# A convolution and a mixture of experts on one core: a later wait, earlier loads and a fourth slot before the loop

### What is the reference?

```python
# x (8, 512, 1024), cond (8, 1024): 8 taps, w_router (8, 1024), w_experts (8, 1024, 1024), all float32
y = causal_depthwise_conv(x, cond) + b
logits = einsum("bsh,eh->bse", y, w_router)
idx = argmax(logits, -1)
all_out = einsum("bsh,efh->bsef", y, w_experts)
return x + take_along_axis(all_out, idx[..., None, None], axis=2)[:, :, 0, :]
```

### Which lines change?

- Three instead of four of the convolution's five bands are built on the chip; the fourth is loaded whole (1 MB), ahead of the fifth. Loads of x are reordered around them.
- In the first group, TensorE waits for the router's diagonals at the first turn and makes that turn before the fourth convolution. ScalarE's order follows.
- In VectorE's list of taps, the placing of group 1 moves up by one tap, the choice of group 2 by five.
- The leading expert's first four weight chunks are loaded before the first slots' rows of y.
- The third slot's rows of x have a buffer of their own (`x_third`), gathered early.
- Slot 3 is written out in front of the loops, which now begin at slot 4 (`LOOP`).
- The second part of the slot table is computed after slot 3's rows are prepared.

The diff, cut to its core:

```diff
-BUILT = 4
+BUILT = 3
...
+LOOP = FIRST + 1
+ROUNDS = -(-(MOST_SLOTS - LOOP) // RING)
+SLOTS = LOOP + ROUNDS * RING + 3
...
             load_pe(2)
-            load_dve(2)
+            load_bands(3)
             load_bands(4)
             load_pe(3)
+            load_dve(2)
             load_dve(3)
...
             sp.wait_ge(first_known, 1)
+            e = sp.value_load(one_i[0:1, 0:1], min_val=0, max_val=EXPERTS - 1)
+            sp.wait_ge(taps_done, TAPS_DONE[DVE_UNITS - 2])
+            load_lead(e, LEAD_ORDER[0])
+            sp.wait_ge(taps_done, TAPS_DONE[DVE_UNITS - 1])
+            for c in LEAD_ORDER[1:4]:
+                load_lead(e, c)
 
             sp.wait_ge(y_out[0], 2 * TPG * 16)
             sp.wait_ge(y_out[1], TPG * 16)
             load_first(0)
             load_first(1)
-            e = sp.value_load(one_i[0:1, 0:1], min_val=0, max_val=EXPERTS - 1)
-            sp.wait_ge(taps_done, TAPS_DONE[DVE_UNITS - 1])
-            for c in LEAD_ORDER:
-                if c == 0:
-
-                    sp.wait_ge(conv_mm, PE_UNITS)
+
+            sp.wait_ge(conv_mm, PE_UNITS)
+            for c in LEAD_ORDER[4:]:
                 load_lead(e, c)
...
             act.wait_ge(band_in, 16)
-            for c in range(1, BUILT, 2):
-                for i in range(CH):
-                    sp_ = spread_taps(c, i)
-                sp_.then_inc(bands_act, 1)
-                copy_conv(0, c // 2)
+            for i in range(CH):
+                sp_ = spread_taps(1, i)
+            sp_.then_inc(bands_act, 1)
+            copy_conv(0, 0)
             act.wait_ge(router_in, 16)
             for j in range(PHASES):
                 sp_ = spread_router(j)
             sp_.then_inc(router_ready, 1)
+            copy_conv(0, 1)
             for g in range(LAST):
                 copy_conv(g, 2)
-                copy_conv(g, 3)
-                copy_rows(g, 0)
                 if g == 0:
                     seed(2)
+                    copy_rows(g, 0)
+                    copy_conv(g, 3)
+                else:
+                    copy_conv(g, 3)
+                    copy_rows(g, 0)
                 copy_rows(g, 1)
...
+            high_y(LOOP, LOOP % RING)
+            load_y(act, slot_row(LOOP + 2), (LOOP + 2) % RING)
+            high_w(LOOP)
...
+            def residual_third():
+
+                dve.wait_ge(gemm_chunk, 3 * HC)
+                dve.wait_ge(third_got, 16)
+                V.tensor_tensor(x_third[:, :], out_ps[0], x_third[:, :], ALU.add).then_inc(res_done, 1)
...
             choose(1)
-            add_taps(4)
+            add_taps(3)
             place_rows(1)
-            add_taps(NEXT - 8)
-            add_taps(11)
+            add_taps(NEXT - 7)
+            add_taps(6)
             choose(2)
-            add_taps(3)
+            add_taps(2)
             place_rows(2)
             find_lead()
-            add_taps(NEXT - 14)
+            add_taps(NEXT - 8)
...
             slot_table(0, EARLY, first_table)
-            slot_table(EARLY, SLOTS, table_ready)
             turn_blocks(FIRST, FIRST % RING, FIRST // RING + 1)
             residual(1, 1, 1)
             low_y(FIRST, FIRST % RING)
             low_w(FIRST)
+            slot_table(EARLY, SLOTS, table_ready)
+            turn_blocks(LOOP, LOOP % RING, LOOP // RING + 1)
+            residual_third()
+            low_y(LOOP, LOOP % RING)
+            low_w(LOOP)
...
                     for k in range(RING):
-                        t = i * RING + (FIRST + k)
-                        r = (FIRST + k) % RING
-                        turn_blocks(t + 1, (r + 1) % RING, i + ((FIRST + k + 1) // RING + 1))
-                        residual(t - 1, (r + 1) % RING, i + ((FIRST + k - 1) // RING + 1))
-                        low_y(t + 1, (r + 1) % RING)
+                        t = i * RING + (LOOP + k)
+                        o = (LOOP + k + 1) % RING
+                        turn_blocks(t + 1, o, i + ((LOOP + k + 1) // RING + 1))
+
+                        residual(t - 1, o, i + 2)
+                        low_y(t + 1, o)
                         low_w(t + 1)
             with dve.If(last < full):
-                residual(last * RING + (FIRST + 1), (FIRST + 1) % RING, last + ((FIRST + 1) // RING + 1))
+                residual(last * RING + (LOOP + 1), (LOOP + 1) % RING, last + 3)
...
                 if g:
                     rank(g - 1)
+                    conv(g, 3)
+                    turn_and_logits(g, 0)
                 else:
                     pe.wait_ge(router_ready, 1)
-                conv(g, 3)
-                turn_and_logits(g, 0)
+                    turn_and_logits(g, 0)
+                    conv(g, 3)
                 turn_and_logits(g, 1)
...
             gemm(2, 0, True)
+            pe.wait_ge(first_table, 1)
+            gemm(FIRST, FIRST % RING, load_of(FIRST))
             pe.wait_ge(table_ready, 1)
...
             gather_x(0, ids_first[:, 0, 0:1])
             gather_x(1, ids_first[:, 1, 0:1])
+            gather_third()
             scatter_y(LAST)
...
                     for k in range(RING):
-                        t = i * RING + (FIRST + k)
-                        r = (FIRST + k) % RING
-                        o = (r + 1) % RING
+                        t = i * RING + (LOOP + k)
+                        o = (LOOP + k + 1) % RING
                         if k:
                             scatter(t - 1, o, idx[:, o:o + 1])
 
-                        pool.wait_ge(row_out[o], (i + ((FIRST + k - 1) // RING + 1)) * 16)
-                        take_ids(o, i + ((k + 1) // RING + 1), i * RING + (k + 2))
+                        pool.wait_ge(row_out[o], (i + 2) * 16)
+                        take_ids(o, i + 2, i * RING + (k + 3))
                         gather_x(o, idx[:, o:o + 1])
                         load_ids(t + 3, o)
                     with pool.If(i < full):
-                        scatter(i * RING + (FIRST + 1), (FIRST + 1) % RING, idx[:, (FIRST + 1) % RING:(FIRST + 1) % RING + 1])
+                        scatter(i * RING + (LOOP + 1), (LOOP + 1) % RING, idx[:, (LOOP + 1) % RING:(LOOP + 1) % RING + 1])
```

More of the change, by code:

```diff
@@ L99 @@
 RING = 2
-ROUNDS = -(-(MOST_SLOTS - FIRST) // RING)
-SLOTS = FIRST + ROUNDS * RING + 3
+LOOP = FIRST + 1
+ROUNDS = -(-(MOST_SLOTS - LOOP) // RING)
+SLOTS = LOOP + ROUNDS * RING + 3
 FILL = 8
@@ L238, in build @@
         router_w = over("router_w", [P, N_PE, SUB, EXPERTS], raw_at + 5 * KB)
-        cmp = over("cmp", [P, 3, SLOTS, EXPERTS], pre_at + 4 * GT)
+        cmp = over("cmp", [P, 3, SLOTS - EARLY, EXPERTS], pre_at + 4 * GT)
+        x_third = over("x_third", [P, H], pre_at + 2 * 4 * GT)
+        assert 3 * (SLOTS - EARLY) * EXPERTS <= GT
         cst = sb("cst", [P, N_CONST])
@@ L343, in build @@
         row_out = [sem(f"row_out{k}") for k in range(RING)]
+        third_got = sem("third_got")
+        third_out = sem("third_out")
         def load_y(queue, row, k):
@@ L598, in _ @@
                     for k in range(RING):
-                        t = i * RING + (FIRST + k)
-                        high_y(t + 1, (FIRST + k + 1) % RING)
-                        load_y(act, slot_row(t + 3), (FIRST + k + 1) % RING)
+                        t = i * RING + (LOOP + k)
+                        high_y(t + 1, (LOOP + k + 1) % RING)
+                        load_y(act, slot_row(t + 3), (LOOP + k + 1) % RING)
                         high_w(t + 1)
@@ L790, in slot_table @@
                 step(V.tensor_copy(load_i[:, :], load_f[:, :]))
-                step(V.tensor_scalar(one[:, 3:4], one[:, 2:3], -float(FIRST), None, ALU.add))
+                step(V.tensor_scalar(one[:, 3:4], one[:, 2:3], -float(LOOP), None, ALU.add))
                 step(V.tensor_scalar(one[:, 4:5], one[:, 3:4], -1.0, None, ALU.add))
@@ L1047, in _ @@
                 with pe.If(i < last + 1):
-                    gemm(i * RING + FIRST, FIRST % RING, load_of(i * RING + FIRST))
+                    gemm(i * RING + LOOP, LOOP % RING, load_of(i * RING + LOOP))
                     with pe.If(i < full):
-                        gemm(i * RING + (FIRST + 1), (FIRST + 1) % RING, load_of(i * RING + (FIRST + 1)))
+                        gemm(i * RING + (LOOP + 1), (LOOP + 1) % RING, load_of(i * RING + (LOOP + 1)))
         @block.gpsimd
@@ L1116, in scatter, with gather_third, scatter_third @@
                                      oob_is_err=False).then_inc(row_out[k], 16)
+            def gather_third():
+                pool.wait_ge(taps_done, TAPS_DONE[DVE_UNITS - 1])
+                pool.sem_inc(dma_allowed, 1)
+                G.indirect_dma_start(x_third[:, :], None, x_rows, at(ids_first[:, 2, 0:1]), bounds_check=last_token,
+                                     oob_is_err=False).then_inc(third_got, 16)
+            def scatter_third():
+                pool.wait_ge(res_done, 3)
+                pool.sem_inc(dma_allowed, 1)
```

(23 more changed lines are left out.)

### Where does the old version spend its time?

The page is one execution under the profiler, slowest core; times in us unless marked ns, Lnnn a source line. Parts: engine busy times, 40 slices in busy tenths (PEclk is TensorE's granted clock), DMA queues, the critical chain, the costliest instruction groups (busy, mean ns, idle before and its releaser), DMA issues.

```text
span 594.8 us, 10141 instructions
## 1 busy us (share of the span) xinstructions
PE 551.1 (93%) x3135; PEld 476.8 (80%) x3136; DVE 346.2 (58%) x402; ACT 196.9 (33%) x372; POOL 209.3 (35%) x219
## 2 busy tenths in 40 slices
PE   9699999979499959999989999999999999999990
PEld 7699999979398838888868888888888888888870
DVE  7989999596018853343886842438426723384830
ACT  7765665433257000100553410114105201151500
POOL 1400586744622752243222324322234033222331
PEclk9799999959799989999989999999999999999995
DMA  8334675805585639764899975458665964586452
GB/s 345 147 134 145 213 290 180 317 18 201 190 293 195 233 114 317 257 186 157 251 373 297 357 237 179 141 176 305 199 202 158 353 194 120 178 306 209 141 176 71
DMA packets 53894, 127.21 MB, mean 214 GB/s; under 512 B 7792, under 2 KB 28144, under 8 KB 53744
## 3 DMA queue, kind: packets, MB, share of 16 engines
q0 software_dynamic: 17440, 54.58, 26.0%
q1 hardware_dynamic: 15552, 53.25, 25.6%
q10 hardware_dynamic: 20880, 19.09, 11.7%
HBM read 91.24 MB, written 40.52 MB: 222 GB/s over the span
## 4 chain that ended last, share of the span: by engine, by line
PE 86%; issue 4%; ACT 4%; DVE 2%; ACTq 1%; POOL 0%; DVEq 0%; POOLq 0%
PE ps L1028 61%; PE ps L921 12%; PE ps L953 6%; PE ps L936 4%; PE ps L938 2%; ACT y_all L452 1%; ACT w_sb L493 1%; ACT bands L523 1%; PE ps L974 1%; ACT router_d L440 1%; ACTq L348 1%; DVE w_sb L801 0%; DVE y_cols L816 0%; ACT w_sb L498 0%; DVE x_row L829 0%
## 5 line engine op out<-in xcount | busy, mean ns | idle before, releaser
L1028 PE MATMUL ps<-w_sb,ys 128*128 128x512 f32 x1680 | 386.5, 392 | 8.9 <-issue 6.2
L1028 PEld LDWEIGHTS ps<-w_sb,ys 128*128 128x128 f32 x1680 | 317.6, 189 | 77.0 <-issue 7.8
L816 DVE STREAM_TRANSPOSE y_cols<-y_blk 128x1024 f32<-128x1024 f32 x36 | 44.8, 1243 | 159.7 <-PE ps L1028 136.0
L509 ACT CAST ys<-y_cols 128x1024 fp32r<-128x1024 f32 x36 | 37.9, 1053 | 270.8 <-DVE y_cols L816 239.3
L921 PE MATMUL ps<-x_all,bands 128*128 128x128 f32 x640 | 83.0, 288 | 13.1 <-issue 7.7
L921 PEld LDWEIGHTS ps<-x_all,bands 128*128 128x128 f32 x640 | 78.7, 202 | 15.3 <-issue 9.7
L643 DVE SCALAR_TENSOR_TENSOR y_pre<-x_all,cst,y_pre 128x1024 f32<-128x1024 f32 x72 | 87.1, 1278 | 2.8 <-ACT y_pre L463 2.7
L953 PE MATMUL ps<-cst,y_all 128*128 128x128 f32 x256 | 75.5, 301 | 4.3 <-issue 3.1
L801 DVE TENSOR_TENSOR w_sb<-w_raw,w_sb 128x1024 fp32r<-128x1024 f32 x56 | 64.2, 1218 | 19.8 <-ACT w_sb L493 19.8
L1125 POOL COPY idx<-idx_in_sb 128x1 int32<-128x1 int32 x33 | 11.2, 339 | 153.2 <-DMA out<-x_row,idx 135.3
L1115 POOL DMA_INDIRECT out<-x_row,idx x32 | 36.8, 1150 | 69.8 <-DVE x_row L829 62.0
(11 more groups left out here) (122 smaller groups left out, 237.7 us busy)
## 6 DMA issues: line engine op xcount, KB each, us to landing
w_raw<-experts SPq DMA_DIRECT2D x56, 512.0 KB, 7.2
y_blk<-y_sorted ACTq DMA_DIRECT2D x144, 128.0 KB
x_all<-x_t SPq DMA_DIRECT2D x32, 520.0 KB, 5.9
w_lead<-experts SPq DMA_DIRECT2D x8, 512.0 KB, 7.1
bands<-conv_full SPq DMA_DIRECT2D x1, 1024.0 KB, 10.2
y_blk<-y_sorted SPq DMA_DIRECT2D x8, 128.0 KB
idx_in_sb<-id_sorted POOLq DMA_DIRECT2D x35, 1.0 KB
x_row<-x_rows,idx POOLq DMA_INDIRECT x33
```

Source lines behind the costliest of these rows:

```text
L816: V.transpose(y_cols[k][:, :, :].rearrange("p m (t i) -> p t m i", t=4), y_blk[:, k, :, :, :]).then_inc(y_blocks, 1)
L1028: mm = nc.tensor.matmul(out_ps[k][:, f * HALF:(f + 1) * HALF], ys[:, a, k, c, :], w_sb[:, (b * HC + c) * H + f * HALF:(b * HC + c) * H + ( ...
```

### What were the times without the change?

| what | value |
|---|---|
| time, median of 3 | 598.03 us (597.96 to 598.49) |
| the profiled execution | 596.72 us, span 594.8 us |
| TensorE busy | 551.1 us (93%), mean granted clock 0.955 |
| VectorE busy | 346.2 us (58%) |
| ScalarE busy | 196.9 us (33%) |
| GpSimd busy | 209.3 us (35%) |
| chain that ended last | TensorE 86%, issue 4%, ScalarE 4%, VectorE 2% |

### What did the forecast say?

The prediction took TensorE, busy 93% of the span, to bound the kernel. 598.0 - 7 (start) - 4 (stall at 118 us) + 6.5 (end) = 593.5 us, range 586 to 601.

### Did it help?

The edit cost 0.61% of the run time.

The changed kernel takes 601.48 us, the median of ten executions (599.76 to 603.11), beside 597.93 us for the kernel before (ten executions on the same chip, 596.15 to 598.91). The ratio is 1.0061, with a 95% interval of 1.0042 to 1.0081: slower by 0.6%.

What follows compares the result with a forecast made beforehand.

Steps and rivals of the forecast that it cites:

- 11 us won at the front: Before the GEMM: 7 us from the router's wait and slower convolution at the start, 4 us from the stall at 118 us.
- The router's wait at the start: Near the start, TensorE's 5.40 us wait for the router's diagonals and 1.90 us of slower fourth convolution go: some 7 us.
- TensorE is gapless from there to 118 us, and VectorE follows: After the third convolution, TensorE runs without waits until 118 us; VectorE keeps up because its seed comes sooner.
- 4 us back from the first stall and nothing from the second: During scatters of rows and ids, shifted positions return some 4 us at 118 to 133 us, none at 150 to 163.
- the first stall: Between 118 and 133 us, TensorE busy 11.47 of 15 us at clock 0.63; some 4 us expected back.
- the second stall: Between 150 and 163 us, TensorE busy 5.32 of 13 us at clock 0.73; no gain expected, as 2 MB of weights join.
- the strongest reason given for a loss: Early weight loads lengthen the stall at 150 us by some 7 us, the earlier one stays: 604 us; slower had chance 0.26.
- The end, forecast at 6.5 us: In the last round, preparing a nonexistent slot adds 4.0 us of transpose, copy, gather and load, plus a landing of 2 to 3.
- The middle: The middle of the GEMM gains nothing, since TensorE waited for no table there.
- the smaller term: The cost at the tail from preparing a slot that does not exist, about 6.5 us.

### Why was the prediction wrong?

**The main cause.** The change is slower because the fourth slot in front of the loop leaves the loop 31 slots, an odd number, for rounds of two. The last round then prepares a slot that does not exist, and that work stands behind the last matmul. From the last matmul to the end of the span it took 15.1 us before, and 23.5 and 24.2 us in two profiles of the changed kernel. With the preparation skipped where there is no slot, and all else as in the change, it was 15.5 us in both profiles and the kernel took 0.9769 of the time before (0.9722 to 0.9816); on another chip, beside the changed kernel itself, 0.9857 (0.9764 to 0.9951) against 1.0109 (1.0034 to 1.0183). In the profiles of that pair, neither with the pause of GpSimd told of below, the spans differ by 7.1 us (595.8 and 588.7) and the ends by 8.0; the medians differ by more, since the changed kernel's executions differ among themselves, and what of that is the pause isn't shown. All six traces with the empty slot have an end of 23.5 to 24.2 us, all five without it one of 15.0 to 15.5. The forecast had this cost, at 6.5 us, against 11 us won at the front. In fact the 8.4 to 9.1 us lost there meet a gain at the front of 9.4 us in one execution and 1.25 in another.

**The router's wait at the start was right.** It was to give 7 us: 5.40 of waiting and 1.90 of a slower convolution. The convolution behind the one that had waited started at 24.84 us instead of 32.40, 7.56 us sooner.

**"TensorE is gapless from there to 118 us, and VectorE follows" failed first.** VectorE followed by 3.12 us only: the choice of group 0's experts began at 54.07 us instead of 57.19. The earlier seed could give VectorE little more than the 2.75 us that it had waited for it, and from there to the choice it shows no wait, before or after; the forecast did not price VectorE's own work. TensorE, now 7.56 us ahead, waited 2.34 us for it, and the next convolution took 5.45 us instead of 3.82, while the granted clock of 50 to 60 us was 0.83. Of the lead 3.42 us were left. With the choice moved three taps up that wait was gone, but 0.86 us of it reached the next convolution, because TensorE then stood for 3.11 us until VectorE had placed the group's rows (the cast ended at 60.12 us, TensorE went on at 60.22). The lead is bounded by VectorE's whole list of work, not by one wait.

**"4 us back from the first stall and nothing from the second" had the wrong split.** In the second profile of the changed kernel the lead was 3.6 us ahead of the first stall (103.15 us instead of 106.76), 4.5 behind most of it (128.01 instead of 132.55), and 9.4 when the GEMM began (176.55 instead of 185.96): about 1 us from the first stall, about 5 from the second. The total at the front, 9.4 us, came near the forecast of 11 there. The early weights did not lengthen the second stall, which was the strongest reason given for a loss: the loaded band, the later wait, the earlier choices and the early weights without the fourth slot took 0.9807 of the time before (0.9755 to 0.986).

**A pause that the forecast did not have.** In the first profile of the changed kernel GpSimd's issue of one scatter took 16.65 us, with the DMA at 46 GB/s meanwhile. The next group's scatters began 8.05 us later than in the second profile of the same program, which had no pause (107.33 and 99.28 us), the convolution behind the first stall 8.45 later (136.46 and 128.01), and the GEMM 8.2 later: 1.25 us sooner than before instead of 9.4. The other kernels with the loaded band, the later wait and the early weights divide the same way: in three traces without the pause the GEMM begins at 176.3 to 177.0 us, in four with it at 180.9 to 187.1. So the pause took 8.2 us of the front's gain in that execution, and the program alone doesn't settle whether it comes. The two profiles put the changed kernel at +8.2 and +1.0 us of span, 603.0 and 595.8 beside 594.8, and the growth of the median measured, 3.55 us, lies between. How many of the timed executions had a pause isn't known, as only the profiled ones show it.

**The end, forecast at 6.5 us, cost 8.4 in the profile without a pause.** The mechanism was right; what was mis-sized is the last scatter, taken as it had been. The empty slot's transpose delayed its issue by 0.74 us (3.27 us after the last matmul, 2.53 before). Its traffic lasted 3.7 us from the issue (575.60 to about 579.3) instead of 2.9 (582.26 to about 585.1); the load of the empty round's rows, 512 KB, started just ahead of it, and without that load the last scatter's traffic took 2.9 to 3.0 us in all five traces. GpSimd saw it land 1.05 us after that (580.35), a step that nothing had to wait for before. Copy, gather and id load then took 2.99 us (580.35 to 583.34) and the id load's traffic another 2.0 (to about 585.4), as forecast. The last 0.7 us stand behind all traffic: the span ended 10.4 us after it, 9.7 before. The sum, 0.74 + 0.8 + 1.05 + 2.99 + 2.0 + 0.7, is 8.3 us.

The Trainium skill, "Perfetto Trace Analysis", section "DMA Instruction — SWDGE (GPSIMD)", says that the end which the profiler gives to such an instruction is the last descriptor written, not the data landed. The trace agrees: the scatter's issue is shown as 1.24 us long, and what waited for its landing started 4.75 us after the issue began.

**The middle won nothing, as forecast, and lost 2.0 us once.** From its start to its last matmul the GEMM took 393.8 us before, 394.1 and 395.8 in the two profiles of the changed kernel. Part of the 2.0 us lies in ten microseconds from 120 us behind the GEMM's start: TensorE was busy for 9.39 us there at a granted clock of 0.66 (296.55 to 306.55 us), before for 10.00 at 0.83 (305.96 to 315.96). The forecast put this at nothing; what lowered the clock more stays open.

The forecast took 11 us off at the front, left the GEMM as it was and put 6.5 us on at the end; without the pause these three came out 1.6, 2.0 and 1.9 us dearer, and with it the front alone 9.75. With the sizes of the profile without a pause, the sum is 594.8 - 9.4 + 2.0 + 8.4 = 595.8 us of span: no gain even then. What the prediction took for the smaller term nearly equals all that the front gives, and a pause turns it into a loss.

### What carries over to other kernels?

When slots are moved from a loop of fixed width into the code ahead of it, count what is left for the loop: an odd rest makes the last round prepare a slot that isn't there, behind the last matmul where nothing hides it, and a guard around that preparation shortened the end from 23.5 to 15.5 us here. A wait removed from one engine is won only as far as the engines that feed it follow, so price the next wait on each of them: here 7.56 us at 25 us were 3.42 at 66 us. Where the engine that a profile names for a wait had long been done, read in the program what is waited for. Take a second profile of the same program before a difference is put down to the code, since the two here differ by 7.2 us of span.

### What did the runs show of the hardware that was not expected?

GpSimd's issue of a scatter of 128 rows can stop for 16.65 us (17.59 in one trace), in the same place in six of eleven traces: the issue of the first group's fifth scatter stood, the later ones waited (in the changed kernel the next began 16.96 us after it), and the DMA fell to 46 GB/s from 363 in an execution without it. It began next to a stretch of twelve additions by VectorE with two operands in SBUF (69.40 to 83.82 us) and ended at 85.56, inside four shorter ones that follow (83.75 to 87.67). The same stretch passed without a pause in another execution of the same program, where the issues that lay in it took 2.08 to 2.10 us each; in a kernel without the fourth slot in front, with a stretch of the same length, they took from 0.96 to 2.02. Shorter stops of 4.00 to 4.98 us, beside three such additions, stand in nine of the eleven traces, the kernel before among them (an issue of 4.00 us from 91.86, additions from 91.32 to 95.01). More packets on GpSimd's queue (17616) or fewer (17440) did not decide it. All six traces with the long pause are of kernels with the fourth slot in front of the loop, of which there are nine, but the kernels without it have two traces in all; whether the fourth slot makes it likelier stays open, as does its cause.

The Trainium skill, "SBUF — State Buffer", section "SBUF: two separate sides", says that VectorE and GpSimd share one pair of ports, that whoever has it shuts the other out for a whole instruction, and that GpSimd can't write its descriptors, so that the DMA stands idle, while VectorE runs an instruction in a mode that uses both ports. For VectorE's instructions with two inputs in SBUF, as these additions are, it has the lock only against GpSimd work that reads SBUF. The idle DMA inside the pause would fit a want of descriptors. That one issue stood for 16.65 us, across twelve instructions, and that the same stretch passed without a pause in another execution isn't told by it, and no run here shows which instruction held the ports.
